# Keys and values fetched in eight and four pieces, one turning moved, six identity products added

**Trace summary.** The page is one execution under the profiler, slowest core; times in us unless marked ns, Lnnn a source line. Parts: engine busy times, 40 slices in busy tenths (PEclk is TensorE's granted clock), DMA queues, the critical chain, the costliest instruction groups (busy, mean ns, idle before and its releaser), DMA issues. The chain is left out here.

```text
span 2453.6 us, 39151 instructions
## 1 busy us (share of the span) xinstructions
PE 1994.3 (81%) x14383; PEld 1408.9 (57%) x14383; DVE 1542.0 (63%) x3706; ACT 1122.1 (46%) x2221; POOL 991.9 (40%) x886
## 2 busy tenths in 40 slices
PE   5887789799999976863493788699589788889998
PEld 3666579666666754431393456467367566654443
DVE  6996512367767764978413875511498598966775
ACT  4886434244444433224331566333144467654442
POOL 3544255344343223747475742162576200112332
PEclk9997799899999988985696888899699899999999
DMA  3000478300000014989792100432231100002221
GB/s 111 1 2 12 160 225 222 104 14 10 12 12 10 1 35 151 330 265 296 252 324 86 27 14 1 145 98 78 67 120 51 40 2 2 2 36 74 78 78 48
DMA packets 127192, 220.56 MB, mean 90 GB/s; under 512 B 19782, under 2 KB 65775, under 8 KB 122425
## 3 DMA queue, kind: packets, MB, share of 16 engines
q1 hardware_dynamic: 103132, 155.77, 19.3%
q0 software_dynamic: 23872, 62.29, 9.0%
HBM read 153.05 MB, written 64.95 MB: 89 GB/s over the span
## 5 line engine op out<-in xcount | busy, mean ns | idle before, releaser
L389 POOL TENSOR_TENSOR L1x_soft<-L1x_soft,L1x_rinv 128x616 f32<-128x616 f32 x64 | 77.7, 1215 | 211.4 <-DVE L1x_rinv L318 211.1
L2069 ACT ACTIVATE L3f_hT<-banks,L3f_b 128x512 f32<-128x512 f32 x128 | 88.0, 687 | 137.2 <-PE banks L2088 130.4
L2014 DVE TENSOR_TENSOR L3f_hT<-L3f_hT,L3f_spread 128x512 f32<-128x512 f32 x128 | 99.7, 802 | 35.2 <-ACT L3f_hT L2069 32.8
L2579 POOL DMA_INDIRECT L0e_rows<-xn_rows,L0f_token_of x78 | 77.9, 999 | 108.3 <-issue 61.7
L2101 PE MATMUL banks<-L3f_hT,L3f_w 128*128 128x512 f32 x256 | 121.4, 598 | 0.0
L2088 PE MATMUL banks<-L3f_xT,L3f_w 128*128 128x512 f32 x256 | 120.1, 592 | 0.6 <-PEq L664 0.6
L2895 ACT ACTIVATE L0e_hT<-banks,L0e_w 128x256 f32<-128x256 f32 x156 | 69.2, 473 | 97.5 <-PE banks L2938 97.5
L821 POOL TENSOR_TENSOR L0x_soft<-L0x_soft,L0x_rinv 128x1232 f32<-128x1232 f32 x32 | 71.9, 2247 | 100.5 <-DVE L0x_rinv L746 100.5
L2579 POOL DMA_INDIRECT L1h_rows<-xn_rows,L1f_token_of x72 | 74.9, 1040 | 76.6 <-POOLq L2332 46.8
L2911 DVE TENSOR_TENSOR L0e_y<-banks,L0e_w 128x256 f32<-128x256 f32 x39 | 16.5, 424 | 123.4 <-PE banks L2947 123.4
L2579 POOL DMA_INDIRECT L2e_rows<-xn_rows,L2f_token_of x64 | 63.9, 999 | 73.7 <-POOLq L2332 39.9
(11 more groups left out here) (596 smaller groups left out, 5872.8 us busy)
## 6 DMA issues: line engine op xcount, KB each, us to landing
hidden<-L1h_hid SPq DMA_DIRECT2D x24, 768.0 KB, 5.2
L0e_w<-in_L0f_w SPq DMA_DIRECT2D x39, 320.0 KB, 3.5
L0e_w<-in_L0f_w SPq DMA_DIRECT2D x39, 258.0 KB, 3.2
mixed<-L1m_out SPq DMA_DIRECT2D x32, 256.0 KB, 4.1
L3f_spread<-L3f_gates SPq DMA_DIRECT2D x8, 1024.0 KB, 7.3
L3x_keys<-L_keys SPq DMA_DIRECT2D x6, 1232.0 KB
xn_rows<-L1f_xn_all SPq DMA_DIRECT2D x3, 2048.0 KB, 8.7
L1h_w<-in_L1f_w SPq DMA_DIRECT2D x24, 256.0 KB, 5.4
```

The source lines that it names most:

```text
L389: pool.tensor_tensor(tile, tile, rinv[n % 2][:, :].unsqueeze(2).to_broadcast([P, U, NK]), ALU.mult).then_inc(probs_ready, 1)
L2014: dve.tensor_tensor(tile, tile, spread[t % 2][:, e, :], ALU.mult).then_inc(weighed, 1)
L2069: act.activation(hT[m % 3][:, c, :], hid_bank[(FC * m + c) % 4][:, :], ACT.Relu, bias=b1[:, FC * e + c:FC * e + c + 1]).then_inc(hid_out, 1)
L2579: return pool.indirect_dma_start(out, None, net.xn_rows[:, :], bass.IndirectOffsetOnAxis(routed.token_of[:, tile:tile + 1], 0), bounds_che ...
```

**Timings so far.**

| what | value |
|---|---|
| median of 3 runs | 2456.21 us |
| lowest, highest | 2450.27, 2457.06 us |
| profiled execution, its own time | 2455.36 us |
| its span | 2453.6 us |
| TensorE busy (weight loads) | 81% (57%) of the span |
| VectorE, ScalarE, GpSimd busy | 63%, 46%, 40% |
| mean granted TensorE clock | 0.904 |
| HBM read and written | 153.05 and 64.95 MB |
| stage L0e in the span | about 290 to 461 us |
| stage L2e | about 1584 to 1727 us |
| head of the self attention | about 1932 to 1950 us |

**Reference program.**

```
x = x + L0_ffn(layernorm(x))     # 8 experts, top 2 of each token, 128 -> 512 -> 128, gelu
x = x + L1_xattn(layernorm(x))   # 16 heads of 64; k = context @ Wk, v = context @ Wv
...
x = x + L2_ffn(layernorm(x))     # 8 experts over equal chunks of sorted tokens, gelu
x = x + L3_xattn(layernorm(x))   # 8 heads of 64; k = context @ Wk, v = context @ Wv
x = x + L3_ffn(layernorm(x))     # its first part is a self attention, 16 heads of 8:
#   q, k, v = src @ Wq + bq, src @ Wk + bk, src @ Wv + bv
#   out = softmax(q k^T * 8^-0.5) v;  x = ln(src + out @ Wo + bo); then 8 experts
```

**Change tried.**

1. `Early.fetch` moves one piece instead of everything: two heads of keys (128x616 numbers, 308 KB) and one batch's values (77x512, 154 KB). There are four pieces for each unit, so eight for layer 1 and four for layer 3, with the same bytes in all.
2. In L0e piece k is issued behind the weight loads of tile 4k + 5, which follow the output of tile 4k + 1. In L2e pieces are issued behind the stores of tiles 2, 4, 6 and 8.
3. In L2e TensorE makes the hidden products of tile 0 ahead of the turning of tile 1.
4. In the head of the self attention TensorE makes three products of the identity with itself, 512 columns each, before the first turning, two before the queries and one before the values. Nothing reads them.

```
+def warm_up(net, pe, bank, times):
+    for _ in range(times):
+        pe.matmul(bank[:, :], net.ident[:, :], net.ident[:, :].unsqueeze(1).to_broadcast([P, 4, P]), start=True, stop=True)
@@ packed_attention_stage, TensorE
             if own:
                 value_bias(pe)
+                warm_up(net, pe, turn_bank[0], 3)
             tokens_job(pe, 0)
             keys_job(pe, 0)
+            if own:
+                warm_up(net, pe, turn_bank[0], 2)
             queries_job(pe, 0)
+            if own:
+                warm_up(net, pe, turn_bank[0], 1)
             values_job(pe, 0)
@@ class Early
+    PIECES = 4
...
+        self.pieces = self.PIECES * self.units
+
+    def begin(self):
         self.fetched = self.net.sem(f"{self.name}_fetched_early")
-        for u in range(self.units):
-            sp.dma_start(self.keys[:, 8 * u:8 * u + 8, :, :], self.kept["keys"][0, u, :, :, :, :]).then_inc(self.fetched, 16)
-            sp.dma_start(self.vals[:, :, 512 * u:512 * u + 512], self.kept["vals"][0, u, :, :, :]).then_inc(self.fetched, 16)
+
+    def fetch(self, sp, k):
+        u, i = divmod(k, self.PIECES)
+        h = 8 * u + 2 * i
+        sp.dma_start(self.keys[:, h:h + 2, :, :], self.kept["keys"][0, u, :, 2 * i:2 * i + 2, :, :]).then_inc(self.fetched, 16)
+        sp.dma_start(self.vals[:, i, 512 * u:512 * u + 512], self.kept["vals"][0, u, :, i, :]).then_inc(self.fetched, 16)
@@ chunk_experts, SyncE
-            early.fetch(sp)
+            early.begin()
             for h in range(2 * E):
+                if h >= 3 and h % 2 and h // 2 <= early.pieces:
+                    early.fetch(sp, h // 2 - 1)
@@ chunk_experts, TensorE
             turn(0)
+            hidden(0)
             turn(1)
-            hidden(0)
@@ gated_experts, SyncE
+            early.begin()
             for j in range(T + R):
-                if j == R:
-                    early.fetch(sp)
+                if j >= R + 2 and (j - R - 2) % 4 == 0 and (j - R - 2) // 4 < early.pieces:
+                    early.fetch(sp, (j - R - 2) // 4)
```

More of the change, by code:

```diff
@@ L1081, in __init__ @@
         self.net, self.name, self.kept, self.units = net, name, kept, heads // 8
-    def fetch(self, sp):
+        self.pieces = self.PIECES * self.units
+    def begin(self):
         self.fetched = self.net.sem(f"{self.name}_fetched_early")
-        for u in range(self.units):
-            sp.dma_start(self.keys[:, 8 * u:8 * u + 8, :, :], self.kept["keys"][0, u, :, :, :, :]).then_inc(self.fetched, 16)
-            sp.dma_start(self.vals[:, :, 512 * u:512 * u + 512], self.kept["vals"][0, u, :, :, :]).then_inc(self.fetched, 16)
+    def fetch(self, sp, k):
[3 more added lines that the diff above has]
+        sp.dma_start(self.vals[:, i, 512 * u:512 * u + 512], self.kept["vals"][0, u, :, i, :]).then_inc(self.fetched, 16)
     def end(self, sp):
-        sp.wait_ge(self.fetched, 32 * self.units)
+        sp.wait_ge(self.fetched, 32 * self.pieces)
 class Latent:
```

**After the run.** The edit saved 0.58% of the run time.

| what | before | changed |
|---|---|---|
| median | 2457.93 us (15 runs) | 2445.64 us (15 runs) |
| lowest, highest | 2450.27, 2473.89 us | 2439.62, 2454.51 us |
| profiled execution | 2455.36 us | 2449.74 us |
| its span | 2453.6 us | 2447.9 us |
| mean granted clock | 0.904 | 0.900 |

The ratio of the changed kernel to the one before is 0.9942, with a 95% interval of 0.9925 to 0.996: 14.2 us less (9.8 to 18.4); the two medians themselves differ by 12.3. It is faster, by more than the 0.3% that a measurement tells, and 2445.64 lies in the range of 2434 to 2448.

The account below looks back on a forecast made before the run. TensorE's products bound L0e, apart from a weight wait behind the early fetch; waits and a low clock held the other heads. From 2455.36 us, -9.8 (L0e) - 3.2 (L2e) - 3.0 (self attention) = -16.0 gave 2439.4, range 2434 to 2448.

Parts of the forecast that it names:

- The early fetch out of L0e's head: L0e, tiles 0 to 3: without the fetch ahead of it, tile 4's weight load lands sooner; 11.3 us gained.
- The remaining 0.3 for tile 0 itself: L0e's start: tile 0's own output comes 0.3 us (0 to 0.4) sooner without the early fetch.
- The pieces' cost: L0e: eight pieces lose 1.5 us (0 to 4.8), 1 for the eighth and 0.5 for the seventh, in the crowded stretch.
- L2e's head: L2e's start: gathers land sooner, and tile 1's hidden products begin at 1602.9 instead of 1606.09, -3.2 us (-3.4 to -0.8).
- this rival: L2e's head: the clock falls in TensorE's short wait for a gather, -0.8 us instead of -3.2, 2441.8 us; chance 0.08.
- The moved turning's worth: L2e's head: without moving tile 1's turning behind tile 0's hidden products, about 1.2 us of the gain would be gone.
- The identity products: Self attention's head: products nobody reads raise the clock, so VectorE's first maximum comes 3.0 us sooner.
- The worse bound: Self attention's head: the clock stays low and the identity products cost +4.0 us, at 2.08 us each +4.7.
- The rest of the term, 4.4 us of shorter steps: Self attention's head: turning, keys, queries, values and scores each get shorter at the high clock, 4.4 us in all.
- The rival of a cold head: Self attention's head: spaced steps don't hold the clock up, products only delay, +4.0 us instead of -3.0, 2446.4 us; chance 0.11.
- The slower rival: L0e: the pieces' 16 transfers each hold the engines 3.5 us, weights wait 32.7 us, +15.2 us, 2470.6 us; chance 0.02.
- the estimate of about 2455 us: L0e's pieces by the skill's fit, 2.0 us plus bytes over 436 GB/s: 40.7 us if not overlapping, time about 2455.

**Why the prediction was right, and where it wasn't.**

**The early fetch out of L0e's head, -11.3 forecast.** From tile 0 to tile 3 the outputs took 22.21 us and take 11.19, -11.02; forecast for this were -10.64 - 0.38. The mechanism is shown from both sides: all pieces at the head bring the stall back. The remaining 0.3 for tile 0 itself wasn't there: its output is at 307.91 against 307.77, 17.35 us after the stage's first gather in both.

**The pieces' cost, +1.5 forecast.** Early in the stage they cost nothing in the changed kernel's profile, as said, and 0 to 1.1 us in the four others with its list. The crowded end lost 3.74 us against 2.30, which is the forecast's +1.44, but that is luck and not a hit: profiles with no piece near it lost 2.3 to 6.5 us there, so what a piece adds isn't resolved. The step that failed is the reason: the prediction read the share of 0.93 there as engines filled with traffic, and priced the eighth piece by what room was left. It was four empty tiles gathering one row: with distinct rows the same pieces cost nothing there. The changed kernel's own trace has signs of it: loads were to land within 5.5 us and took up to 7.8, and a step of 5.09 us ended before the eighth piece was issued. An engine time of 1.62 us a piece was near: from 226 to 259 GB/s the share rose by 0.09 over 81 us, 7.3 us for five pieces, 1.5 each.

**L2e's head, -3.2 forecast, -3.48 measured.** The order of events was as forecast: the first turning 8.00 us after the cast (forecast 7.8), the third turning waiting for a gather (1.56 us), GpSimd the bound. The clock did not fall in that wait (3.60 us behind it), so this rival falls. The first hidden products were slower than taken, 6.46 against 6.03 us, and hidden behind that same gather. The moved turning's worth was given as 1.2 us and is 1.5. By the averages of two profiles before and nine after (28.90 and 26.01 us) the gain is 2.9.

**The identity products, -3.0 forecast, -4.0 measured.** The term that was mis-sized is the first one, the turning made 1.1 us late by slow products. The three took 2.74 us, so they ran at full clock from the start, and the turning was not late at all: TensorE waited 1.05 us more for VectorE. The model was taken from L0e, behind 8.52 us of idling; here layer 3's attention keeps TensorE in work, 12.17 of the 13.5 us from 1915 on at a clock of 1.00, until 0.65 us before the stage. That doesn't decide it, though: ten profiles have the 2.74, and one has 4.29 behind the same work (12.18 of 13.5 us at 1.00). What does is open. Even the better bound, -3.6, was passed (over ten profiles with the products and two before the gain is 3.7). The worse bound was added up wrongly: six products at 2.08 us each, less the waits of 3.48, 2.93 and 0.78 us, are +5.3 and not +4.7, which would move the slow end of the range by 0.6 us. The rest of the term, 4.4 us of shorter steps, came out: 1.11 to 0.66, 2.08 to 1.12, 2.07 to 1.12, 2.08 to 1.16, 1.86 to 1.14 are 4.0, and the loss of 0.3 was none. The rival of a cold head falls with it. For the turning itself the row was to be taken and not the rule (the Trainium skill, TensorE: Matmul & The Clock Gate, Part 4), and this trace disagrees with the rule once more: 0.66 us at the high clock. Whether turnings alone would raise the clock, no run here shows.

**The slower rival** (every transfer holds the engines for its landing time) falls with the windows: 81 of 81 us busy. With it falls, for this kernel, the estimate of about 2455 us that the prediction worked out from the Trainium skill, DMA: Bandwidth & Descriptors, whose rule stands in its section Bandwidth. The fit used with it stands in the section Anatomy of one DMA and is for transfers issued from GpSimd, while SyncE issues these. Here 16 transfers well under 1 MiB cost about nothing between weight loads, and a burst of the same bytes 10 to 16 us, in four transfers or in sixteen.

**The sum**, -16.0, against -17.0 in the three places of the first two profiles and -14.2 (9.8 to 18.4) by the timed runs. With all profiles of the same lists averaged the three places give -9.6 - 2.9 - 3.7 = -16.2. The prediction's 2439.4 is 6.2 below the median measured. Part of that is its base: it stood on one profiled execution of 2455.36 us, and the median of 15 runs is 2457.93, 2.6 higher. The rest, 3.6 us, is within what L2x's clock does to a run, which the prediction took as 3 us of spread and which in the profiles alone is 14.6.

What stays open: why TensorE is granted 0.72 in one execution of the latent stage and 0.80 in another that has the same stage (0.80 and 0.76 in the two of the kernel before), whether the change lengthens that stage by a few us, and what a piece costs in the crowded end with the empty tiles as they are.

**What to carry to other kernels.**

Work that nobody waits for soon is to be cut into pieces that fit between the loads that somebody does wait for; the same bytes cost 10 to 11 us as a burst at the head, 16 in mid-stage, 18 at the end and between nothing and 1 us in eight pieces. Where a head or a half-busy stage shows a granted clock under 1, products that nobody reads, put ahead of TensorE's waits, can be worth more than they cost; in the self attention's head those between the waits gave the larger part. And a difference of two profiles is to be split by stage before it is believed, since one stage that was not touched hid two thirds of this one.

**What the runs showed of the hardware.**

- Gathers of 128 times one and the same row are slow: 7.9 us to land against 3.8 for distinct rows in the same place, and the DMA's share was 0.98 at 213 GB/s against 0.77 at 242. Padding slots of a gather should name different rows.
- The granted clock of a stage that keeps TensorE 80 to 84% busy lay between 0.72 and 0.80 in twelve executions of kernels that have this stage alike, and its length between 222 and 207 us; two executions of the very same kernel had 0.80 and 0.76. One more product of 384 columns a step raised it to 0.89 and 0.90, and the stage was 7 to 23 us shorter with more to do.
- With TensorE in work up to a stage's end the next began at the full clock in ten profiles of eleven (2.74 us for three products of 512 columns, 4.29 in the eleventh). In the one run without products between the waits the clock was lost behind a wait of 2.94 us: the queries took 1.64 us and the values 2.08.
